# A graph kernel whose edge stage fetches its last tiles in two ways: fewer of them selected on TensorE, more gathered

### What does this kernel compute?

```python
h = relu(layernorm(x))                       # x: 3125 nodes x 128
x = x + relational(h, src, dst, etype, w)    # two layers, 100000 edges sorted by dst
h = relu(layernorm(x))
x = x + gcn(h, src, dst)                     # two layers

def _rel_layer(h, src, dst, etype, norm, V, comp, loop_w, bias, activation):
    c = comp[etype]                          # 8 factors for each edge
    for b in range(8):
        m = m + c[:, b, None] * (h @ V[b])[src]
    agg = segment_sum(m * norm, dst, num_segments=3125)
    out = agg + bias + h @ loop_w
```

### Which lines change?

Chunks 0 to 72 are treated as before. From chunk 73 on, only chunks with an even number have their last tile selected on TensorE (74, 76, ... 96); the odd ones, 73 to 95, have all eight tiles gathered. Selections are now counted by a number k of their own (85 in place of 97), which sets the double buffers and the semaphore values. GpSimd's loop is split in two at chunk 72, and the loop over pairs of groups ends at group 16 in place of 18, so that groups 16 and 17 are unrolled too.

```diff
+PICK_ALL = LATE * CPG
+PICKS = PICK_ALL + (PICKED - PICK_ALL + 1) // 2
...
+def pick_of(c, j):
+
+    if not isinstance(c, int) or c <= PICK_ALL:
+        return c
+    return PICK_ALL + (c - PICK_ALL) // 2 if j % 2 == 0 and c < PICKED else None
+
+
+def chunk_of(k):
+
+    return PICK_ALL + (k - PICK_ALL) * 2 if isinstance(k, int) and k > PICK_ALL else k
...
-            end = LATE if layer else GROUPS - 3
+            end = LATE - 2 if layer else GROUPS - 3
...
+        def landings(half, is_odd, late):
+
+            if layer == 1 and is_odd and late:
+                return PICK_ALL // 2 * (GATHERS * 16) + (half - PICK_ALL // 2) * (CHUNK * 16)
+            return half * (GATHERS * 16)
...
-                for i in range(GATHERS):
+                for i in range(CHUNK if late and s % 2 else GATHERS):
...
-            with pool.Fori(1, CHUNKS // SLOTS_RING) as m:
+            rounds, all_picked = CHUNKS // SLOTS_RING, PICK_ALL // SLOTS_RING if layer else CHUNKS // SLOTS_RING
+            with pool.Fori(1, all_picked) as m:
                 for s in range(SLOTS_RING):
                     chunk(m, s)
+            if layer == 1:
+                with pool.Fori(all_picked, rounds) as m:
+                    for s in range(SLOTS_RING):
+                        chunk(m, s, late=True)
...
-                    if layer == 1 and not (isinstance(c, int) and c + 1 >= PICKED):
-                        make_pick(c + 1, 1 - s, g * (CPG // 2) + (j + 1) // 2)
-                    if layer == 1 and not (isinstance(c, int) and c >= PICKED):
-                        keep_picked(c, s, (parity * CPG + j) * CHUNK + CHUNK - 1)
+                    following, own = pick_of(c + 1, j + 1), pick_of(c, j)
+                    if layer == 1 and following is not None:
+                        make_pick(following, *((following % 2, following // 2) if isinstance(following, int) else (1 - s, g * (CPG // 2) + (j + 1) // 2)))
+                    if layer == 1 and own is not None:
+                        keep_picked(own, own % 2 if isinstance(own, int) else s, (parity * CPG + j) * CHUNK + CHUNK - 1)
...
-                        if layer == 1 and i == CHUNK - 1:
-                            pe.wait_ge(row_ready, c + 1)
+                        if layer == 1 and i == CHUNK - 1 and pick_of(c, j) is not None:
+                            pe.wait_ge(row_ready, pick_of(c, j) + 1)
...
-                    if layer == 1 and not (isinstance(c, int) and c + 1 >= PICKED):
-                        pick_rows(c + 1, 1 - s)
+                    following = pick_of(c + 1, j + 1)
+                    if layer == 1 and following is not None:
+                        pick_rows(following, following % 2 if isinstance(following, int) else 1 - s)
...
-                    if layer == 1 and not (isinstance(c, int) and c + 2 >= PICKED):
-                        load_sources(c + 2, s)
+                    own = pick_of(c, j)
+                    if layer == 1 and own is not None and not (isinstance(own, int) and own + 2 >= PICKS):
+                        load_sources(own + 2, own % 2 if isinstance(own, int) else s)
```

More of the change, by code:

```diff
@@ L618, in relational_layer @@
             ps_p = [ps("ps_p0"), ps("ps_p1")]
-            fin.ps_last = ps_p[PICKED % 2]
+            fin.ps_last = ps_p[PICKS % 2]
             src_in = [sem(f"src_row_in{i}") for i in range(2)]
@@ L672, in stage, with chunk @@
                 g_.tensor_copy(idx[which][:, :], t.idx[:, bass.ds(c * CHUNK, n)]).then_inc(idx_ready, 1)
-            def chunk(m, s, is_end=False):
+            def chunk(m, s, is_end=False, late=False):
                 c = m * SLOTS_RING + s
@@ L678, in chunk @@
                 landed = (ring_even, ring_odd)[s % 2]
-                hold(pool, landed, (m * (SLOTS_RING // 2) + s // 2) * (GATHERS * 16))
+                hold(pool, landed, landings(m * (SLOTS_RING // 2) + s // 2, s % 2 == 1, late))
                 if s in (0, 2, 4):
@@ L699, in _ @@
                       .then_inc(landed, 16)
-            with pool.Fori(1, CHUNKS // SLOTS_RING) as m:
+            rounds, all_picked = CHUNKS // SLOTS_RING, PICK_ALL // SLOTS_RING if layer else CHUNKS // SLOTS_RING
+            with pool.Fori(1, all_picked) as m:
                 for s in range(SLOTS_RING):
                     chunk(m, s)
+            if layer == 1:
+                with pool.Fori(all_picked, rounds) as m:
+                    for s in range(SLOTS_RING):
+                        chunk(m, s, late=True)
             for s in range(CHUNKS % SLOTS_RING):
-                chunk(CHUNKS // SLOTS_RING, s, is_end=True)
+                chunk(rounds, s, is_end=True, late=layer == 1)
         if layer == 0:
@@ L783, in split_rows, with make_pick @@
                     v.tensor_tensor(part(2), h_rest, part(1), ALU.subtract).then_inc(split_done, 1)
-            def make_pick(c, s, turn):
+            def make_pick(k, s, turn):
                 dve.wait_ge(src_in[s], (turn + 1) * 16)
                 for h, (b0, n) in enumerate(PICK_HALVES):
-                    after(dve, picked, 2 * c + (h - 1))
+                    after(dve, picked, 2 * k + (h - 1))
                     shape = [P, n, P]
@@ L792, in make_pick, with keep_picked @@
                                     node_ids[:, b0:b0 + n].unsqueeze(2).to_broadcast(shape), ALU.is_equal).then_inc(pick_ready, 1)
-            def keep_picked(c, s, slot):
-                dve.wait_ge(picked, 2 * c + 2)
+            def keep_picked(k, s, slot):
+                dve.wait_ge(picked, 2 * k + 2)
                 v.tensor_reduce(ring[:, slot, :], ps_p[s][:, 0:3 * P].rearrange("p (c n) -> p n c", c=3), AX.X, ALU.add)\
@@ L911, in sum_edges @@
                     n = GATHERED - c * CHUNK
-                pe.wait_ge((ring_even, ring_odd)[s], (g * (CPG // 2) + (j // 2 + 1)) * (16 * GATHERS) - 16 * max(0, GATHERS - n))
+                full = GATHERS if layer == 0 or pick_of(c, j) is not None else CHUNK
+                late = isinstance(c, int) and c >= PICK_ALL
+                pe.wait_ge((ring_even, ring_odd)[s], landings(g * (CPG // 2) + (j // 2 + 1), s == 1, late) - 16 * max(0, full - n))
                 pe.wait_ge(c_ready, c + 1)
@@ L935, in turn, with pick_rows @@
                 fin.pe_turn(pe, g)
-            def pick_rows(c, s):
-                after(pe, row_ready, c - 1)
+            def pick_rows(k, s):
+                after(pe, row_ready, k - 1)
                 for h, (b0, n) in enumerate(PICK_HALVES):
-                    pe.wait_ge(pick_ready, 2 * c + (h + 1))
+                    pe.wait_ge(pick_ready, 2 * k + (h + 1))
                     for b in range(b0, b0 + n):
@@ L1002, in _, with load_sources @@
             regs = [act.alloc_register(f"{name}_copy_at{i}") for i in range(2)]
-            def load_sources(c, s):
-                hold(act, pick_ready, 2 * c - 2)
+            def load_sources(k, s):
+                hold(act, pick_ready, 2 * k - 2)
+                c = chunk_of(k)
                 rows = io["src"].rearrange("(a n) -> a n", a=1)
```

### What did one profiled run look like?

The page is one execution under the profiler, slowest core; times in us unless marked ns, Lnnn a source line. Parts: engine busy times, 40 slices in busy tenths (PEclk is TensorE's granted clock), DMA queues, the critical chain, the costliest instruction groups (busy, mean ns, idle before and its releaser), DMA issues. The chain is left out here.

```text
span 2220.7 us, 47818 instructions
## 1 busy us (share of the span) xinstructions
PE 1952.6 (88%) x15923; PEld 1490.7 (67%) x15924; DVE 1198.5 (54%) x2099; ACT 363.4 (16%) x945; POOL 1441.9 (65%) x1562
## 2 busy tenths in 40 slices
PE   1499999999989989999498889888888899999998
PEld 1388888778878778788365656565565666767565
DVE  5454554545545445544456555555565566665743
ACT  2022222221222222213001111111110111101400
POOL 6776777777777777767477777777777666640000
PEclk7555555555555555555589888899898999999999
DMA  5444435444344354342322222222222223331663
GB/s 135 129 105 123 113 103 131 106 112 127 98 117 123 98 128 113 99 118 74 81 60 60 59 60 57 59 59 58 58 57 57 54 81 108 112 90 35 186 210 132
DMA packets 182338, 215.71 MB, mean 97 GB/s; under 512 B 109197, under 2 KB 139424, under 8 KB 182168
## 3 DMA queue, kind: packets, MB, share of 16 engines
q0 software_dynamic: 46944, 96.24, 17.9%
q1 hardware_dynamic: 113334, 106.95, 16.3%
q10 hardware_dynamic: 21890, 10.00, 1.8%
HBM read 187.71 MB, written 25.36 MB: 96 GB/s over the span
## 5 line engine op out<-in xcount | busy, mean ns | idle before, releaser
L689 POOL DMA_INDIRECT ring<-h_rows,rel_idx x1347 | 1296.7, 963 | 455.7 <-issue 419.7
L969 PE MATMUL rel_ps_z<-rel_C,ring 128*128 128x56 f32 x3128 | 559.9, 349 | 88.1 <-DVE ring L797 86.5
L969 PEld LDWEIGHTS rel_ps_z<-rel_C,ring 128*128 128x128 f32 x3128 | 531.4, 261 | 105.1 <-issue 100.0
L791 DVE TENSOR_TENSOR rel_pick<-rel_src_row,dve_bank 128x1664 bf16<-128x1664 int32 x194 | 347.0, 1819 | 341.4 <-DMA rel_src_row<-in_src_dram 216.3
L943 PE MATMUL rel_ps_p<-rel_h_parts,rel_pick 128*128 128x384 bf16 x2425 | 482.9, 364 | 25.1 <-DVE rel_h_parts L783 25.1
L943 PEld LDWEIGHTS rel_ps_p<-rel_h_parts,rel_pick 128*128 128x128 bf16 x2425 | 263.3, 111 | 218.9 <-issue 76.7
L410 DVE TENSOR_SCALAR rel_onehot<-rel_types,type_id 100x1024 bf16<-100x1024 int32 x196 | 143.9, 775 | 249.6 <-DMA rel_types<-in_edge_type_dram 249.6
L757 DVE TENSOR_TENSOR rel_lo<-dve_bank,src_lo_table 128x1024 bf16<-128x1024 f32 x98 | 119.9, 1223 | 234.1 <-PE rel_ps_a L894 234.1
L1029 ACT ACTIVATE rel_A<-rel_ps_a 128x494 f32 (+1 forms) x292 | 145.4, 575 | 498.1 <-PE rel_ps_a L902 495.4
L1029 ACT ACTIVATE rel_ZT<-rel_ps_z 128x304 f32 x292 | 114.4, 426 | 668.5 <-PE rel_ps_z L969 644.4
L420 PE MATMUL rel_ps<-comp_parts,rel_onehot 100*128 100x16 bf16 x4704 | 143.8, 175 | 59.0 <-DVE rel_onehot L410 49.2
(11 more groups left out here) (178 smaller groups left out, 1247.0 us busy)
## 6 DMA issues: line engine op xcount, KB each, us to landing
rel_types<-in_edge_type_dram SPq DMA_DIRECT2D x97, 400.0 KB
ring<-h_rows,rel_idx POOLq DMA_INDIRECT x1347
A_slot<-A_slabs SPq DMA_DIRECT2D x26, 800.0 KB, 4.6
A_slabs<-rel_A SPq DMA_DIRECT2D x25, 800.0 KB, 5.6
A_slot<-A_slabs SPq DMA_DIRECT2D x24, 544.0 KB, 3.9
rel_src_row<-in_src_dram ACTq DMA_DIRECT2D x97, 64.0 KB, 2.9
A_slot<-A_slabs SPq DMA_DIRECT2D x24, 256.0 KB, 2.7
ring<-h_rows,idx_table POOLq DMA_INDIRECT x120
```

Of the source, the lines that this page charges most:

```text
L689: g_.indirect_dma_start(ring[:, s * CHUNK + i, :], None, rows_in, bass.IndirectOffsetOnAxis(ap=idx[which][:, n:n + 1], axis=0)).then_inc(l ...
L791: v.tensor_tensor(pick[:, b0:b0 + n, :], src_row[s][:, :].unsqueeze(1).to_broadcast(shape), node_ids[:, b0:b0 + n].unsqueeze(2).to_broadca ...
L969: ins = m_.matmul(bank(ps_z[s], NB)[:, :, bass.ds(at[i], TW)], ring[:, first + i, :], C[s][:, i, :, :], start=False, stop=(i == n - 1))
```

### What were the times without the change?

| | us |
|---|---|
| measured time, median of 3 | 2224.02 (2219.77 to 2226.48) |
| time of the profiled execution | 2222.43 |
| its span in the trace | 2220.7 |
| PE busy, whole span | 1952.6 (88%) |
| POOL busy, whole span | 1441.9 (65%) |
| selecting matmuls (line 943), 2425 of them | 482.9 |
| gathers of the loop (line 689), 1347 of them | 1296.7 |
| one-hot compares for the selection (line 791), 194 of them | 347.0 |

### What was predicted before the run?

TensorE was taken to set the end: 2224 us, less 50.6 us for twelve selections, plus 9 us coming back (6 us of waits, 3 us of clock), gives 2182 us, with a range from 2173 to 2201 us.

### Did it help?

The edit saved 1.9% of the run time.

| | before | after |
|---|---|---|
| measured time, median | 2222.39 us (10 runs, 2217.27 to 2226.48) | 2180.55 us (9 runs, 2170.26 to 2191.92) |
| ratio | | 0.9814, 95% interval 0.9793 to 0.9835 |
| time of the profiled execution | 2222.43 us | 2182.45 us |
| its span | 2220.7 us | 2180.7 us |
| selecting matmuls | 482.9 us (2425) | 426.0 us (2125) |

The kernel is 1.9% faster, and 2180.55 us lies beside the 2182 us that were forecast.

The account below looks back on a forecast made before the run.

Parts of the forecast that it names:

- TensorE sets the pace, and twelve selections are 50.6 us: Late layer two: TensorE is busy 100.00 of 100 us; removing twelve selections of 4.22 us takes 50.6 us off.
- Some 9 us come back, since TensorE's early slab needs VectorE's sum of the slab before: Late chunks without a selection: early slabs wait for VectorE's sum, 6 us, plus 3 us for a lower clock.
- 0.5 us in each chunk without a selection: Early slab follows the edge matmuls at once and waits for VectorE's sum behind normalisation work; 6 us in all.
- 3 us for the clock: Late stretch: with gaps, TensorE's granted clock may slip from 0.98 towards 0.88; 3 us allowed.
- GpSimd ends near 1980 us and its lead shrinks to two chunks: From chunk 79: 142 gathers at 1.25 us, 186 us with index copies; eight chunks of lead shrink but should suffice.
- the copies of the indices, put at 8 us: GpSimd from chunk 79: index copies bring the 178 us of gathers to some 186 us.
- not at 1995: TensorE, at about 8 us a chunk, was to want chunk 97 near 1995 us.
- 18 chunks of seven and one of six: The 133 gathers GpSimd had left at 1790 us, by which it was placed in chunk 79.
- The compares are taken from VectorE, which isn't the limit: Late chunks: twelve pairs of compares leave VectorE, which does not set the pace; no time was counted for them.
- The rival, that GpSimd starves TensorE and the clock falls for the whole stretch, 2235 us: Every late chunk: a pair costs 15 gathers plus waits, over 20 us, clock 0.88; 2235 us; slower was given 0.02.

### Why was the prediction right?

The main cause of the gain is that TensorE, which was busy without a gap in the late part of layer two, has twelve selections fewer. With the same matmuls put back and everything else of the change left in, the kernel took 2215.00 us in place of 2182.81 us on the same chip, and the late stretch, from the first to the last of the 24 early slabs (pieces of the following stage that TensorE runs between the chunks), took 248.06 us, as it did before the change (248.19 us), in place of 213.49 us. That is 32 us of the 41 by which the change is faster on that chip (before took 2223.41 us). The other 8 us are not in the late stretch, the profiled execution (2221.22 us) hardly has them, and no run explains them: the one other part of the change that could, two groups of chunks unrolled, came out at 0.9973 of before alone (0.9945 to 1.0001), which does not decide it.

- **TensorE sets the pace, and twelve selections are 50.6 us.** Right. The size was 4% high: a selection takes 4.06 us from its start to the next group's, not the 4.22 us of its timeline row, so twelve are 48.7 us. The row's duration holds a modelled end that overlaps what follows.
- **Some 9 us come back, since TensorE's early slab needs VectorE's sum of the slab before.** The mechanism was right, its place and shares were not. The forecast was 0.5 us in each chunk without a selection, and 3 us for the clock. Measured were five waits of about 1.1 us, only in the first chunk of a group, where VectorE splits new rows into parts ahead of the sum; the third chunk of a group, where the normalisation stands, has none. And the clock cost more than the waits: 7.9 us against 5.3. Moving VectorE's sum ahead of the split took away all five waits and all five slow slabs; then only 1.5 us came back in the late stretch in place of the 12.1 and 10.0 us of the two traces of the changed kernel, and the kernel took 2171.35 us in place of 2182.81 us. So nearly all of what came back is shown. By these two sizes alone (48.7 us off, 12 us back) the time would have been some 5 us over the forecast; it came out 1.5 us under. That the sum met the time so closely is in part luck: it was too high by 2 us on what goes and too low by 3 us on what comes back, and some 7 us more were gained outside the late stretch or lie in the spread of the runs, which stays open.
- **GpSimd ends near 1980 us and its lead shrinks to two chunks.** Right in that it suffices, too pessimistic in size. It ended at 1966 us, because the copies of the indices, put at 8 us, took 1.3 us (141 gathers took 133.3 us busy and 42.4 us between, 1.25 us each as forecast), and TensorE began the last chunk, 97, at 2004.6 us, not at 1995. When GpSimd was done, TensorE was in chunk 91 or 92, so the lead was still some six chunks. The working is off by one gather, which changes nothing: 18 chunks of seven and one of six are 132, and the 133rd was the last of chunk 78. Without the twelve gathers the kernel took 2178.23 us, with them 2182.81 us, which is within the spread of the runs, and in the trace nothing waits for them.
- **The compares are taken from VectorE, which isn't the limit.** True of the kernel before, where TensorE did not wait for VectorE in the late stretch, and the step that was thin. With all the compares kept and only the matmuls of the odd selections left out, the kernel took 2204.66 us: only 18 us of the 42 were gained, and TensorE waited 16.2 us for VectorE. VectorE was not full there (27 to 31 of 40 us busy), but its sums stood behind compares that had waited for their loads. The change gets its gain because it takes the whole selection out, not TensorE's part alone.
- **The rival, that GpSimd starves TensorE and the clock falls for the whole stretch, 2235 us,** did not come: GpSimd had waited 14.1 us for TensorE in the late stretch, and 1.2 us of that are left.

### What carries over to other kernels?

Price work taken off a fully busy engine by the distance from its start to the next group's start, and then ask of every other engine whether it can follow at the new pace: here GpSimd could, because it waited 14.1 us, and VectorE with waits of 5.3 us in place of 16.2 us because its share of the work went too. Work that is removed may have been hiding a wait between two engines; look for the longest chain on the other engine that ran beneath it, and where a short one stands behind a long one in that engine's order, put the short one first. Count a gap on TensorE at more than its length when the trace shows a stretch at the lower clock behind it, as here behind 14 of 15 waits of about 1 us in three traces.

### What did the runs show of the hardware?

A gap of 0.96 to 1.14 us on a TensorE that is otherwise busy without a pause was followed by the 1.2 GHz level in five cases of five in the changed kernel's trace: the early slab behind it (17 matmuls of 384 columns) took 4.42 to 4.61 us in place of 2.93, so the gap cost about 2.6 us in all. In a second trace of the same kernel it was five of five again. Without the added gathers it was four of five: behind a gap of 1.06 us the slab took 2.92 us and the granted clock stayed at 1.00. With the matmuls of the odd selections left out and the compares kept, twelve slabs had a gap of 0.61 to 1.25 us ahead of them, and ten of them took 2.92 us, one behind a gap of 1.24 us. So a gap of about 1 us can bring the lower clock and doesn't always, and no run here shows what decides it. Behind a gap of 0.52 us ahead of the changed kernel's first slab the slab took 2.94 us. With the gaps taken away by moving VectorE's sum, all five slabs ran at 2.4 GHz (2.92 or 2.93 us).

TensorE also falls to the lower clock now and then with no gap near: a selection of 5.90 us in place of 4.22, at 1893 and 1958 us of the trace with VectorE's sum moved, in windows where TensorE was busy for 40.00 of 40 us. The Trainium skill, "TensorE: Matmul & The Clock Gate", section "Part 1: The HAM clock gate (the “warmup” mystery)", says that the clock has two levels only, 1.2 and 2.4 GHz. This trace agrees: windows show means such as 0.68 and 0.82 on either side of one at 0.50, and the weight loads in the slow slab come every 0.32 us, twice the 0.162 us from one matmul of the same width to the next in a fast selection.
